# Two-layer adaptive FFN on 8 cores: weight piece 0 loaded ahead of tile 1's x, and two of its products ahead of tile 1's convolution, which gets its own PSUM tensor

## The chip, the cores and the metric

The kernel runs on one Trainium2 chip, on all 8 of its cores. Each core works alone on 8 of the 64 batches, with no exchange between cores. The metric is the device time of the slowest core in microseconds, as a median of several executions. Lower is better.

## The reference

Cut to what matters:

```python
def reference(x, cond, fside, ...):                       # x: (64, 64, 1024)
    # layer 0
    y = grouped_conv1d(x, w_conv, groups=4, taps=9)       # 64 channels -> 64 channels
    y = y + (cond @ c_weight.T)[:, :, None] + fside[None, :, None]
    base = y @ W0.T + b0                                  # 1024 x 1024
    g = top-2 of softmax(y @ W_router.T), normalised      # 8 experts
    x = x + base + 2 * experts(y, lora_A, lora_B, g)      # rank 16
    # layer 1
    y = attention-mixed 1x1 kernels(x, cond) + bias       # MLP on cond, softmax over 8 kernels
    base = y @ W1.T + b1
    g = softmax gate minus a learned threshold, clipped, normalised
    return x + base + 2 * experts(y, A_w, B_w, g)
```

## The kernel before

**Tiles.** A core's 8 batches of 64 channels are 4 tiles of 128 rows. Each tile goes through two layers, so there are 8 steps `n` (0 to 3 are layer 0 on tiles 0 to 3, and 4 to 7 are layer 1). Five engines each run one hand-written instruction list. Semaphores alone order them against each other.

**Split products.** Every large product is made with fp16 operands in three parts. An operand is split into a high part (ScalarE, a copy to fp16) and a low part (VectorE or GpSimd, the fp32 value minus the high part). TensorE then multiplies high by high, high by low and low by high. `SPLITS` numbers these 0, 1 and 2. Product 1 takes the weight's low part, and product 2 the activation's low part.

**Weights.** A layer's weights come as 8 pieces of 128 x 1160 (the 1024 output columns, 128 expert columns and the gate's columns) and one piece of expert weights. SyncE's DMA queue loads them into 6 staging buffers (`load_piece`). ScalarE makes the high part (`split_high`, L416) and VectorE the low part (`split_low`, L564). A staging buffer is loaded again once both parts of its old piece are made.

**Start of layer 0, where the change is.** TensorE runs five warm-up matmuls. Then `spread_band` (L978) makes the convolution's banded matrix, its high parts into `acc[0]` and its low parts into `gat[0]` and `gat[1]`. They are copied out by ScalarE (`band_high`, L501) and VectorE (`band_low`, L771). `split_x` splits the convolution input `xc`: the high part on ScalarE (L423), the low part on VectorE for tile 0 (L574) and on GpSimd for tile 1 (L321). `conv(n)` (L941) runs 24 matmuls of 128 columns for each half tile and writes to `mix`. Between the halves of tile 0 stands `context()` (L988), the sum of the conditioning term. Its operands are `cprodh` (ScalarE, L497) and `cprodl` (GpSimd, L342). VectorE turns it into `ctxb` (L783).

`lift(n)` (L592, VectorE) takes a half of the convolution out of PSUM, adds `ctxb` and writes `act32`. `high(n)` (L431, ScalarE) makes `ah`, and `input_low(n)` (L607, VectorE) makes `al`. A product `first(n, k, i)` is one gate matmul (L879) and two main matmuls (L885) of activation chunk `k` with weight piece `k`. The first product of a tile waits for both halves of `ah`, and the first product 2 for both halves of `al`.

All of `conv(0)` and `conv(1)` go to `mix`. So `conv(1)` waits for `lift(0)`, half by half. `acc[1]` holds the context sum at first and tile 1's sums later.

Of the kernel before, what the change touches and what calls it, by code (L numbers as in the profile page):

```python
# [8 lines left out]
ACT = mybir.ActivationFunctionType  # L9
# [3 lines left out]
P = 128  # L13
CORES = 8
BATCH, CH, L = 64, 64, 1024
NB = BATCH // CORES
# [3 lines left out]
HALF = L // 2  # L20
PH = 8
# [13 lines left out]
S_CONV = 4.0  # L35
# [29 lines left out]
def adaln_ffn(nc, x, x_conv, cond_t, conv_w, w_l0, lora_b0, b_l0, mlp_w, mlp_b2, kern, bias_k,  # L65
# [5 lines left out]
    with ExitStack() as ctx:  # L71
# [3 lines left out]
        def sem(name):  # L75
            return ctx.enter_context(nc.semaphore(name))
# [124 lines left out]
        s_aggl = sem("s_aggl")  # L201

        s_band_h = sem("s_band_h")
        s_band_l = sem("s_band_l")
        s_split_h = sem("s_split_h")
        s_split_l = sem("s_split_l")
        s_xh = [[sem(f"s_xh_{t}_{e}") for e in range(2)] for t in range(TILES)]
# [46 lines left out]
            return acc[(n + 1) % 2 if n == STEPS - 1 and c0 > HALF else n % 2][:, c0:c1]  # L254


        def half_of(tab, n, h):
            return tab[:, :, h * CH:(h + 1) * CH] if layer(n) == 0 else tab[:, h * KT // 2:(h + 1) * KT // 2, :]

# [9 lines left out]
        @block.sync  # L269
        def _(sp):  # L270
            def load_conv(t):
                if t >= 2:
                    for e in range(2):
                        sp.wait_ge(s_xh[t - 2][e], 1)
                        sp.wait_ge(s_xl[t - 2][e], 1)
                sp.dma_start(xc[:, t % 2, :, :], x_conv[t, :, :, :]).then_inc(s_xc[t], 16)

            def load_conv0(e):
                g0 = e * GROUPS
                sp.dma_start(xc[:, 0, g0:g0 + GROUPS, :], x_conv[0, :, g0:g0 + GROUPS, :]).then_inc(s_xc0[e], 16)  # L280

            def load_piece(p):
                if p >= STAGES:
                    sp.wait_ge(s_split_h, p - STAGES + 1)
                    sp.wait_ge(s_split_l, p - STAGES + 1)
                sp.dma_start(staged(p), pieces[p][0]).then_inc(s_piece[p], 16)

            def load_x(t):
                sp.dma_start(res[:, t, :], x[t * P:(t + 1) * P, :]).then_inc(s_x[t], 16)

            sp.dma_start(pair[0:CG, :, :], conv_w[:, PH - 2:PH - 2 + SPAN, :]).then_inc(s_pair[0], 16)
            load_conv0(0)
            load_conv0(1)
            load_conv(1)
            for p in range(LAYER_PIECES):
                load_piece(p)
            load_conv(2)
            load_x(0)
            for p in range(LAYER_PIECES, LAYER_PIECES + 3):
                load_piece(p)  # L300
            load_x(1)
            load_conv(3)
            for p in range(LAYER_PIECES + 3, LAYER_PIECES + 5):
                load_piece(p)
            sp.dma_start(kern_t[:, :, :], kern).then_inc(s_kern, 16)
            load_x(2)
            load_x(3)
            for p in range(LAYER_PIECES + 5, 2 * LAYER_PIECES):
                load_piece(p)
            parts = [(t, c0, c1) for t in range(TILES) for c0, c1 in out_parts(t)]  # L310
            for i, (t, c0, c1) in enumerate(parts):
                sp.wait_ge(s_o, i + 1)
                sp.dma_start(out[t * P:(t + 1) * P, c0:c1], res[:, t, c0:c1]).then_inc(s_out, 16)
            sp.wait_ge(s_out, 16 * len(parts))
# [98 lines left out]
        def _(act):  # L413
# [85 lines left out]
            def band_high(b):  # L499
# [2 lines left out]
                                     acc[0][:, b * HALF:(b + 1) * HALF].rearrange("p (q o) -> p q o", q=PH), ACT.Copy)\  # L502
                    .then_inc(s_band_h, 1)

            act.dma_start(pair[CG:2 * CG, :, :], conv_w[:, PH - 1:PH - 1 + SPAN, :]).then_inc(s_pair[1], 16)
            act.dma_start(cond[:, :], cond_t).then_inc(s_cond, 16)
            band_high(0)
            band_high(1)
            split_x(0, 0)
            context_high()  # L510
            split_x(0, 1)
            split_x(1, 0)
            split_x(1, 1)
            high(0)
            split_high(0)
            split_high(1)
            high(1)
            split_high(2)
# [42 lines left out]
        def _(dve):  # L561
# [16 lines left out]
            def lift(n, halves=(0, 1)):  # L578
# [8 lines left out]
                    dve.wait_ge(s_low, 2 * (n - 1))  # L587
                for h in halves:
                    dve.wait_ge(s_fill, 2 * n + h + 1)
                    part = mix[:, h * HALF:(h + 1) * HALF]  # L590
                    if layer(n) == 0:
                        nc.vector.tensor_tensor(  # L592
                            half_of(act32[:, n % 2], n, h).rearrange("p c (g o) -> p g c o", g=GROUPS),
# [172 lines left out]
                dve.wait_ge(s_pair_h, 1)  # L766
                low(pairs[0:2 * CG, 1, :, :], pair[:, :, :], pairs[0:2 * CG, 0, :, :], S_CONV, s_pair_l)

            def band_low(b):
                dve.wait_ge(s_band_mm, 2 + b + 1)  # L770
                nc.vector.tensor_copy(band[:, 1, PH * b:PH * (b + 1), :],  # L771
                                      gat[b][:, :].rearrange("p (q o) -> p q o", q=PH)).then_inc(s_band_l, 1)

            def side_bias():

# [3 lines left out]
            def context():  # L779

                dve.wait_ge(s_ctx_mm, 1)
                dve.wait_ge(s_fsc, 1)
                nc.vector.scalar_tensor_tensor(  # L783
                    out=ctxb[:, :, :], in0=acc[1][:, 0:NB * CH].rearrange("p (b o) -> p b o", b=NB), scalar=S_CONV,
                    in1=fsc[:, :].unsqueeze(1).broadcast_to([P, NB, CH]), op0=ALU.mult, op1=ALU.add)\
                    .then_inc(s_ctx, 1)

# [1 line left out]
            nc.vector.memset(pairs[4 * CG:P, :, :, :], 0.0).then_inc(s_pad[1], 1)  # L789
            pair_high()  # L790
            pair_low()
            band_low(0)
            band_low(1)
            split_x(0, 0)
            side_bias()
            split_x(0, 1)
            context()
            lift(0)
            input_low(0)
            lift(1, (0,))  # L800
            split_low(0)
            lift(1, (1,))
            split_low(1)
            input_low(1, (0,))
# [60 lines left out]
        def _(pe):  # L865
# [55 lines left out]
            def conv(n, halves=(0, 1)):  # L921

                for e in halves:
                    if n:
                        pe.wait_ge(s_lift, 2 * (n - 1) + e + 1)
                    for i, (a, b) in enumerate(SPLITS):
                        if a == 0:
# [6 lines left out]
                            pe.wait_ge(s_mlp_act, 5)  # L934
                        for win in range(2):
                            if n == 0:
                                pe.wait_ge((s_band_h, s_band_l)[b], win + 1)
                            for g in range(e * GROUPS, (e + 1) * GROUPS):

                                c0 = (g % GROUPS) * CG  # L940
                                m = nc.tensor.matmul(mix[:, g * P:(g + 1) * P], xp[:, n % 2, g, a, win:win + P],  # L941
                                                     band[:, b, PH * win:PH * (win + 1), c0:c0 + CG],
                                                     start=(i == 0 and win == 0 and g % GROUPS == 0),
                                                     stop=(i == 2 and win == 1 and g % GROUPS == GROUPS - 1))
# [38 lines left out]
            def context():  # L983

                pe.wait_ge(s_ones, 1)
                for i, (part, there) in enumerate(((cprodh, s_cprodh), (cprodl, s_cprodl))):
                    pe.wait_ge(there, 1)
                    m = nc.tensor.matmul(acc[1][:, 0:NB * CH], onesh[:, :], part[:, :, :].rearrange("p b o -> p (b o)"),  # L988
                                         start=(i == 0), stop=(i == 1))
                m.then_inc(s_ctx_mm, 1)  # L990

# [46 lines left out]
            conv(0, (0,))  # L1038
            context()
            conv(0, (1,))  # L1040
            conv(1)

            for n, k, i in ((0, 0, 0), (0, 0, 2), (0, 1, 0), (0, 0, 1), (0, 1, 2)):
                first(n, k, i)
            pe.wait_ge(s_ctx, 1)
            for n, k, i in ((1, 0, 0), (1, 0, 1), (0, 1, 1), (0, 2, 0), (1, 1, 0), (0, 2, 2), (1, 1, 1), (0, 2, 1),
                            (0, 3, 0), (1, 2, 0), (0, 3, 2), (0, 3, 1), (0, 4, 0)):
                first(n, k, i)
# [118 lines left out]
```

## Time and profile before

| | us |
|---|---|
| median of 3 runs | 135.89 (135.77 to 136.06) |
| the profiled execution, device time | 136.01 |
| its span, first to last instruction, slowest core (core 4) | 134.2 |
| spans of the 8 cores | 133.7 to 134.2 |
| TensorE busy, core 4 | 129.4 (96%) |
| VectorE busy | 91.0 (68%) |
| ScalarE busy | 50.6 (38%) |
| GpSimd busy | 34.6 (26%) |
| mean granted TensorE clock, core 4 (the other seven) | 0.998 (1.000) |

The span is shorter than the device time by 1.8 us, which lies ahead of the first instruction and behind the last. A matmul's end is modelled, so two rows of TensorE can overlap in the listing. The distance between the starts of rows is the safer measure of what it gets through.

### The profile page before, as it was taken

To read this page: it belongs to the slowest core of one execution; us is meant where nothing else is said; L and a number is where in the kernel's file an instruction comes from. 1 tells how busy PE (TensorE), PEld (TensorE's weight loads), DVE (VectorE), ACT (ScalarE), POOL (GpSimd) and SP (SyncE) were. 2 spreads that over 40 slices of the span, in tenths; PEclk is the share of its full clock that TensorE was granted. 3 is DMA by queue.
4 is the path that set the end of the run, shared out by engine and by line. 5 is a ranking of instruction groups with operands and counts; after the bars stand their busy time and mean duration, and the time that the engine had idled before them with its cause. 6 is when DMAs were issued, how large, how long until landed. Compare 5 with 4: busy or idle time off the path is not lost.

```text
span 134.2 us, 2565 instructions; the slowest of 8 cores (133.7 to 134.2 us)
## 1 busy us (share of the span) xinstructions
PE 129.4 (96%) x1013; PEld 74.3 (55%) x1013; DVE 91.0 (68%) x182; ACT 50.6 (38%) x85; POOL 34.6 (26%) x58
## 2 busy tenths in 40 slices
PE   6989999999999999999999999999999999999992
PEld 1458745546584647646446457456554646464562
DVE  3288998668897989997898598656570637145130
ACT  3465874997227625030954911304030103010000
POOL 6339887000020023050655054100620000000000
PEclk9999999999999999999999999999999999999999
DMA  3999999989999999959568868644388400022022
GB/s 95 193 273 290 305 327 306 289 327 309 310 330 260 286 358 261 235 138 166 177 122 203 132 112 194 134 73 156 88 134 89 154 11 0 0 100 61 0 78 78
DMA packets 7740, 24.01 MB, mean 179 GB/s; under 512 B 1200, under 2 KB 1584, under 8 KB 7728
## 3 DMA queue, kind: packets, MB, share of 16 engines
q1 hardware_dynamic: 5360, 17.17, 40.5%
q0 software_dynamic: 2192, 6.56, 25.4%
q8 instruction: 8, 0.13, 0.4%
q10 hardware_dynamic: 176, 0.11, 0.4%
q14 instruction: 4, 0.03, 0.1%
HBM read 19.51 MB, written 2.10 MB: 161 GB/s over the span
## 4 chain that ended last, share of the span: by engine, by line
PE 68%; DVE 15%; DMA 7%; issue 4%; ACT 3%; DVEq 0%; ACTq 0%; SPq 0%
PE acc L885 44%; PE acc L909 7%; DMA stage<-w_l_dram 7%; PE gat L879 6%; DVE w L564 4%; PE mix L960 3%; PE mix L941 2%; PE mix L1033 2%; DVE xc L748 2%; PE acc L978 2%; DVE xp L574 2%; DVE act L592 1%; PE gat L978 1%; DVE al L607 1%; ACT L463 1%
## 5 line engine op out<-in xcount | busy, mean ns | idle before, releaser
L885 PE MATMUL acc<-w,ah 128*128 128x512 f16 (+2 forms) x272 | 68.3, 367 | 0.0
L885 PE MATMUL acc<-w,al 128*128 128x512 f16 (+2 forms) x136 | 40.1, 366 | 0.0
L885 PEld LDWEIGHTS acc<-w,ah 128*128 128x128 f16 x272 | 24.5, 98 | 21.6
L564 DVE SCALAR_TENSOR_TENSOR w<-stage,w 128x1160 f16<-128x1160 f32 (+1 forms) x16 | 21.6, 1375 | 2.7 <-ACT w L416 2.6
L431 ACT ACTIVATE ah<-act 128x512 f16<-128x512 f32 x16 | 9.6, 629 | 30.7 <-DVE act L598 19.3
L885 PEld LDWEIGHTS acc<-w,al 128*128 128x128 f16 x136 | 12.7, 98 | 12.7
L416 ACT ACTIVATE w<-stage 128x1160 f16<-128x1160 f32 (+1 forms) x16 | 18.1, 1162 | 3.2 <-DMA stage<-w_l_dram 3.2
L879 PE MATMUL gat<-w,ah 128*128 128x136 f16 (+1 forms) x128 | 16.2, 223 | 0.0
L879 PEld LDWEIGHTS gat<-w,ah 128*128 128x128 f16 x128 | 10.8, 98 | 5.5 <-DVE w L564 0.5
L941 PE MATMUL mix<-band,xp 128*128 128x128 f16 x192 | 11.9, 219 | 0.7 <-DVE xp L574 0.4
L879 PE MATMUL gat<-w,al 128*128 128x136 f16 (+1 forms) x64 | 12.4, 223 | 0.0
L700 DVE SCALAR_TENSOR_TENSOR res<-acc,res 128x512 f32<-128x512 f32 (+2 forms) x9 | 5.4, 629 | 10.0 <-PE acc L909 10.0
L941 PEld LDWEIGHTS mix<-band,xp 128*128 128x128 f16 x192 | 11.0, 98 | 2.0 <-DVE xp L574 0.6
L379 POOL DMA_DIRECT2D res<-b_l_dram x4 | 3.7, 918 | 29.6 <-DVE res L684 29.6
L607 DVE TENSOR_TENSOR al<-act,ah 128x512 f16<-128x512 f32 x16 | 10.7, 699 | 0.8 <-ACT ah L431 0.6
L909 PE MATMUL acc<-lora,hwh 128*128 128x512 f16 (+2 forms) x34 | 8.5, 366 | 0.2 <-DVE hwl L564 0.2
L598 DVE SCALAR_TENSOR_TENSOR act<-mix,aggb 128x512 f32<-128x512 f32 x8 | 5.2, 686 | 4.9 <-PE mix L960 4.9
L386 POOL DMA_DIRECT2D x1s<-x1h x8 | 4.4, 562 | 12.8 <-ACT x1h L457 12.8
L879 PEld LDWEIGHTS gat<-w,al 128*128 128x128 f16 x64 | 6.4, 100 | 1.5
L450 ACT ACTIVATE hwh<-gat 128x128 f16<-128x128 f32 x8 | 2.2, 272 | 13.3 <-PE gat L919 13.3
L564 DVE SCALAR_TENSOR_TENSOR hwl<-gat,hwh 128x128 f16<-128x128 f32 x8 | 2.3, 285 | 6.4 <-ACT hwh L450 6.4
L386 POOL DMA_DIRECT2D x1s<-x1l x8 | 4.1, 522 | 9.2 <-DVE x1l L691 9.2
(122 smaller groups left out, 139.8 us busy)
## 6 DMA issues: line engine op xcount, KB each, us to landing
stage<-w_l_dram SPq DMA_DIRECT2D x8, 580.5 KB, 14.3
stage<-w_l_dram SPq DMA_DIRECT2D x8, 580.0 KB, 11.3
res<-b_l_dram POOLq DMA_DIRECT2D x8, 512.0 KB, 6.4
res<-x_dram SPq DMA_DIRECT2D x4, 512.0 KB, 16.4
out_dram<-res SPq DMA_DIRECT2D x7, 256.0 KB, 2.8
xc<-x_conv_dram SPq DMA_DIRECT2D x3, 516.0 KB, 9.4
stage<-lora_b_dram SPq DMA_DIRECT2D x2, 512.0 KB, 7.5
x1s<-x1h POOLq DMA_DIRECT2D x8, 128.0 KB, 4.2
```

The costliest lines, as they stand in the source:

```text
L386: pool.dma_start(x1s[batch_rows((e + part) % 2), t, e, :], (x1h, x1l)[part][batch_rows(e), :])\
L416: nc.scalar.activation(pieces[p][1], staged(p), ACT.Copy, scale=S_W).then_inc(s_split_h, 1)
L431: nc.scalar.activation(half_of(ah[:, n % 2], n, h), half_of(act32[:, n % 2], n, h), ACT.Copy)\
L564: return nc.vector.scalar_tensor_tensor(out=dst, in0=full, scalar=scale, in1=high, op0=ALU.mult, op1=ALU.subtract).then_inc(done, 1)
L598: nc.vector.scalar_tensor_tensor(out=half_of(act32[:, n % 2], n, h), in0=part.rearrange("p (j n) -> p j n", n=P), scalar=1.0 / S_AGG, in1= ...
L607: nc.vector.tensor_tensor(half_of(al[:, n % 2], n, h), half_of(act32[:, n % 2], n, h), half_of(ah[:, n % 2], n, h), ALU.subtract).then_inc ...
L700: nc.vector.scalar_tensor_tensor(out=res[:, t, cols], in0=sums(n, c0, c1), scalar=PSUM1, in1=res[:, t, cols], op0=ALU.mult, op1=ALU.add).t ...
L879: m = nc.tensor.matmul(gat[n % 2][:, 0:width], operand(n, a, k), w[:, k, b, L:L + width], start=(k == 0 and i == 0), stop=(k == KT - 1 and ...
L885: nc.tensor.matmul(sums(n, c0, c1), operand(n, a, k), w[:, k, b, c0:c1], start=(k == 0 and i == 0), stop=False)
L909: m = nc.tensor.matmul(sums(n, c0, c1), (hwh, hwl)[a][:, n % 2, :], lora[layer(n)][:, b, c0:c1], start=False, stop=(i == 2))
L941: m = nc.tensor.matmul(mix[:, g * P:(g + 1) * P], xp[:, n % 2, g, a, win:win + P], band[:, b, PH * win:PH * (win + 1), c0:c0 + CG], start= ...
L960: m = nc.tensor.matmul(mix[:, c0:c0 + CH], x1s[:, t, e, j * P:(j + 1) * P], part[:, e, t, :], start=(i == 0), stop=(i == 1))
```

## The change

- **DMA order.** SyncE's queue loads weight piece 0 ahead of tile 1's `xc`, not behind it.
- **TensorE.** After `conv(0)` it waits for `ctxb` and runs two products of piece 0 on tile 0, (0,0,0) and (0,0,2). Only then comes `conv(1)`. That convolution goes to `acc[1]`, not to `mix`, and no longer waits for `lift(0)`. The context sum moves from `acc[1]` to `gat[0]`, and waits until `gat[0]`'s band half has been copied out.
- **ScalarE.** It gets the copy of the second low band half (`band_low1`), from VectorE. `split_high(0)` and `high(0)` now stand ahead of tile 1's two `split_x`.
- **VectorE.** It loses that copy. `split_low(0)` stands ahead of both halves of `lift(1)`, not between them.
- **GpSimd.** Its list is unchanged. Its `split_x(1, e)` wait for ScalarE's.

```diff
             load_conv0(1)
+            load_piece(0)
             load_conv(1)
-            for p in range(LAYER_PIECES):
+            for p in range(1, LAYER_PIECES):
                 load_piece(p)
...
+            def band_low1():
+                act.wait_ge(s_band_mm, 4)
+                nc.scalar.activation(band[:, 1, PH:2 * PH, :], gat[1][:, :].rearrange("p (q o) -> p q o", q=PH),
+                                     ACT.Copy).then_inc(s_band_l[1], 1)
...
             context_high()
+            band_low1()
             split_x(0, 1)
+            split_high(0)
+            high(0)
             split_x(1, 0)
             split_x(1, 1)
-            high(0)
-            split_high(0)
             split_high(1)
...
-            band_low(0)
-            band_low(1)
+            band_low0()
             split_x(0, 0)
...
             input_low(0)
+            split_low(0)
             lift(1, (0,))
-            split_low(0)
             lift(1, (1,))
...
-                    if n:
+                    if n >= 2:
                         pe.wait_ge(s_lift, 2 * (n - 1) + e + 1)
...
+                pe.wait_ge(s_band_l[0], 1)
...
-                    m = nc.tensor.matmul(acc[1][:, 0:NB * CH], onesh[:, :], part[:, :, :].rearrange("p b o -> p (b o)"),
+                    m = nc.tensor.matmul(gat[0][:, 0:NB * CH], onesh[:, :], part[:, :, :].rearrange("p b o -> p (b o)"),
...
             conv(0, (1,))
+            pe.wait_ge(s_ctx, 1)
+            first(0, 0, 0)
+            first(0, 0, 2)
             conv(1)
-
-            for n, k, i in ((0, 0, 0), (0, 0, 2), (0, 1, 0), (0, 0, 1), (0, 1, 2)):
+            for n, k, i in ((0, 0, 1), (0, 1, 0), (0, 1, 2)):
                 first(n, k, i)
-            pe.wait_ge(s_ctx, 1)
```

TensorE from the context sum to the fourth product, before. The row of 72 is the second half of `conv(0)` (24) and all of `conv(1)` (48), and each product is one `gat` and two `acc` matmuls:

```order
L941 MATMUL mix<-band,xp 128x128 x24
L988 MATMUL acc<-cprodh,onesh 128x512
L988 MATMUL acc<-cprodl,onesh 128x512
L941 MATMUL mix<-band,xp 128x128 x72
L879 MATMUL gat<-w,ah 128x136
L885 MATMUL acc<-w,ah 128x512 x2
L879 MATMUL gat<-w,al 128x136
L885 MATMUL acc<-w,al 128x512 x2
```

The same place in the changed kernel:

```order
L950 MATMUL mix<-band,xp 128x128 x24
L998 MATMUL gat<-cprodh,onesh 128x512
L998 MATMUL gat<-cprodl,onesh 128x512
L950 MATMUL mix<-band,xp 128x128 x24
L888 MATMUL gat<-w,ah 128x136
L894 MATMUL acc<-w,ah 128x512 x2
L888 MATMUL gat<-w,al 128x136
L894 MATMUL acc<-w,al 128x512 x2
L950 MATMUL acc<-band,xp 128x128 x48
```

The 48 matmuls of `conv(1)` moved behind two products, and the context sum and `conv(1)` changed their PSUM tensors.

ScalarE from the first band copy to the second weight piece, before. `xp<-xc` are the high parts of x, `ah` the activation's and `w` the weight's:

```order
L501 ACTIVATE band<-acc 128x512 x2
L423 ACTIVATE xp<-xc 128x4x129
L497 ACTIVATE cprodh<-aggb 128x512
L423 ACTIVATE xp<-xc 128x4x129 x3
L431 ACTIVATE ah<-act 128x8x64 x2
L416 ACTIVATE w<-stage 128x1160 x2
```

The same place in the changed kernel:

```order
L505 ACTIVATE band<-acc 128x512 x2
L427 ACTIVATE xp<-xc 128x4x129
L501 ACTIVATE cprodh<-aggb 128x512
L511 ACTIVATE band<-gat 128x512
L427 ACTIVATE xp<-xc 128x4x129
L420 ACTIVATE w<-stage 128x1160
L435 ACTIVATE ah<-act 128x8x64 x2
L427 ACTIVATE xp<-xc 128x4x129 x2
L420 ACTIVATE w<-stage 128x1160
```

Tile 1's two `xp<-xc` now stand behind piece 0's high part and behind both halves of `ah`.

VectorE from the band copy to the second weight piece, before:

```order
L771 CAST band<-gat 128x512 x2
L574 TENSOR_TENSOR xp<-xc,xp 128x4x129
L777 TENSOR_SCALAR fsc<-cond 128x64
L574 TENSOR_TENSOR xp<-xc,xp 128x4x129
L783 SCALAR_TENSOR_TENSOR ctxb<-acc,fsc 128x512
L592 TENSOR_TENSOR act<-mix,ctxb 128x4x8x16 x2
L607 TENSOR_TENSOR al<-act,ah 128x8x64 x2
L592 TENSOR_TENSOR act<-mix,ctxb 128x4x8x16
L564 SCALAR_TENSOR_TENSOR w<-stage,w 128x1160
```

The same place in the changed kernel:

```order
L781 CAST band<-gat 128x512
L584 TENSOR_TENSOR xp<-xc,xp 128x4x129
L787 TENSOR_SCALAR fsc<-cond 128x64
L584 TENSOR_TENSOR xp<-xc,xp 128x4x129
L793 SCALAR_TENSOR_TENSOR ctxb<-gat,fsc 128x512
L602 TENSOR_TENSOR act<-mix,ctxb 128x4x8x16 x2
L617 TENSOR_TENSOR al<-act,ah 128x8x64 x2
L574 SCALAR_TENSOR_TENSOR w<-stage,w 128x1160
L602 TENSOR_TENSOR act<-acc,ctxb 128x4x8x16 x2
```

One band copy is gone, and the weight's low part stands right behind the two `al`, ahead of both halves of tile 1's lift.

## Rows read from the trace of the kernel before

**Rows 1.** Two stretches of core 4: length, busy time by engine, clock, DMA share

```profile
7.60:14.68 7.08, 6.36 (x101) 5.61 (x99) 6.38 (x12) 4.39 (x7) 5.66 (x9) 1.00 0.94 287
14.68:31.47 16.79, 16.74 (x107) 8.67 (x105) 13.91 (x14) 12.64 (x15) 7.24 (x12) 1.00 0.95 314
```

**Rows 2.** Core 4, TensorE in order of time: start, length, operation [idle before]

```profile
9.43 0.62 PE L941 MATMUL mix<-band,xp 128*128 128x128 f16 x8 [0.43 <-DVE xp L574]
...
11.99 2.85 PE L941 MATMUL mix<-band,xp 128*128 128x128 f16 x48 [0.17 <-DVE act L592]
14.68 0.22 PE L879 MATMUL gat<-w,ah 128*128 128x136 f16 x1
...
15.17 0.22 PE L879 MATMUL gat<-w,al 128*128 128x136 f16 x1
...
23.61 0.28 PE L996 MATMUL mix<-cond,mlp 128*128 128x8 f32 x2
```

**Rows 3.** Core 0, TensorE in order of time

```profile
6.99 1.11 PE L941 MATMUL mix<-band,xp 128*128 128x128 f16 x16
9.29 0.62 PE L941 MATMUL mix<-band,xp 128*128 128x128 f16 x8 [1.19 <-DVE xp L574]
...
10.18 1.50 PE L941 MATMUL mix<-band,xp 128*128 128x128 f16 x24
11.86 2.85 PE L941 MATMUL mix<-band,xp 128*128 128x128 f16 x48 [0.17 <-DVE act L592]
```

**Rows 4.** Core 0, VectorE in order of time

```profile
6.36 1.29 DVE L771 CAST band<-gat 128x512 f16<-128x512 f32 x2 [2.04 <-PE gat L978]
7.56 1.67 DVE L574 TENSOR_TENSOR xp<-xc,xp 128x516 f16<-128x516 f32 x1
```

**Rows 5.** Core 0, GpSimd in order of time

```profile
7.53 1.15 POOL L342 TENSOR_TENSOR cprodl<-aggb,cprodh 128x512 f16<-128x512 f32 x1 [1.04 <-ACT cprodh L497]
9.90 2.23 POOL L321 TENSOR_TENSOR xp<-xc,xp 128x516 f16<-128x516 f32 x2 [1.22 <-ACT xp L423]
```

**Rows 6.** Core 0, ScalarE in order of time

```profile
7.52 0.64 ACT L423 ACTIVATE xp<-xc 128x516 f16<-128x516 f32 x1
9.18 1.16 ACT L423 ACTIVATE xp<-xc 128x516 f16<-128x516 f32 x2 [1.02 <-DMA xc<-x_conv_dram]
```

**Rows 7.** Core 5, VectorE, then ScalarE, in order of time

```profile
7.14 0.69 DVE L574 TENSOR_TENSOR xp<-xc,xp 128x516 f16<-128x516 f32 x1
7.74 1.15 DVE L777 TENSOR_SCALAR fsc<-cond 128x64 f32<-128x64 f32 x1
...
9.42 0.68 DVE L783 SCALAR_TENSOR_TENSOR ctxb<-acc,fsc 128x512 f32<-128x512 f32 x1
10.13 1.29 DVE L592 TENSOR_TENSOR act<-mix,ctxb 128x512 f32<-128x512 f32 x2
...
10.85 1.23 ACT L431 ACTIVATE ah<-act 128x512 f16<-128x512 f32 x2 [0.25 <-DVE act L592]
```

**Rows 8.** Core 4, VectorE, then GpSimd, in order of time

```profile
8.46 0.91 DVE L574 TENSOR_TENSOR xp<-xc,xp 128x516 f16<-128x516 f32 x1
...
12.63 1.31 DVE L607 TENSOR_TENSOR al<-act,ah 128x512 f16<-128x512 f32 x2
...
16.35 1.43 DVE L564 SCALAR_TENSOR_TENSOR w<-stage,w 128x1160 f16<-128x1160 f32 x1
17.70 0.77 DVE L607 TENSOR_TENSOR al<-act,ah 128x512 f16<-128x512 f32 x1
...
16.70 1.22 POOL L364 TENSOR_SCALAR_AFFINE_SELECT rep<-rep 8x128 f32<-8x128 f32 x1
```

**Rows 9.** DMA issues of the whole run: count, KB, us to landing (median)

```profile
bk<-bias_k_dram POOLq DMA_DIRECT2D x1, 2.0 KB, 7.0
```

**Rows 10.** Core 4, the first weight piece alone: issue length and start, time to landing

```profile
L286 SPq DMA_DIRECT2D stage<-w_l_dram x1: 432/432/432, 2.6 to 2.6; - x1
...
DMA to landing us min/median/max: 8.7/8.7/8.7
```

More of the change, by code:

```diff
@@ L203, in adaln_ffn @@
         s_band_h = sem("s_band_h")
-        s_band_l = sem("s_band_l")
+        s_band_l = [sem(f"s_band_l{i}") for i in range(2)]
         s_split_h = sem("s_split_h")
@@ L254, in sums, with filled @@
             return acc[(n + 1) % 2 if n == STEPS - 1 and c0 > HALF else n % 2][:, c0:c1]
+        def filled(n):
+            return acc[1] if n == 1 else mix
         def half_of(tab, n, h):
@@ L589, in lift @@
                     dve.wait_ge(s_fill, 2 * n + h + 1)
-                    part = mix[:, h * HALF:(h + 1) * HALF]
+                    part = filled(n)[:, h * HALF:(h + 1) * HALF]
                     if layer(n) == 0:
@@ L767, in pair_low, with band_low0 @@
                 low(pairs[0:2 * CG, 1, :, :], pair[:, :, :], pairs[0:2 * CG, 0, :, :], S_CONV, s_pair_l)
[L769 to L772, printed above, removed]
+            def band_low0():
+                dve.wait_ge(s_band_mm, 3)
+                nc.vector.tensor_copy(band[:, 1, 0:PH, :],
+                                      gat[0][:, :].rearrange("p (q o) -> p q o", q=PH)).then_inc(s_band_l[0], 1)
             def side_bias():
@@ L783, in context @@
                 nc.vector.scalar_tensor_tensor(
-                    out=ctxb[:, :, :], in0=acc[1][:, 0:NB * CH].rearrange("p (b o) -> p b o", b=NB), scalar=S_CONV,
+                    out=ctxb[:, :, :], in0=gat[0][:, 0:NB * CH].rearrange("p (b o) -> p b o", b=NB), scalar=S_CONV,
                     in1=fsc[:, :].unsqueeze(1).broadcast_to([P, NB, CH]), op0=ALU.mult, op1=ALU.add)\
@@ L936, in conv @@
                             if n == 0:
-                                pe.wait_ge((s_band_h, s_band_l)[b], win + 1)
+                                pe.wait_ge(*((s_band_h, win + 1), (s_band_l[win], 1))[b])
                             for g in range(e * GROUPS, (e + 1) * GROUPS):
                                 c0 = (g % GROUPS) * CG
-                                m = nc.tensor.matmul(mix[:, g * P:(g + 1) * P], xp[:, n % 2, g, a, win:win + P],
+                                m = nc.tensor.matmul(filled(n)[:, g * P:(g + 1) * P], xp[:, n % 2, g, a, win:win + P],
                                                      band[:, b, PH * win:PH * (win + 1), c0:c0 + CG],
```

## The prediction

> **What bounds the kernel now.** Read the table of busy times by stretch first [rows 1]. From 14.68 to 31.47 us TensorE is busy for 16.74 of 16.79 us on core 4, at the full clock (1.00, the 2.4 GHz level). In the stretch ahead of it, 7.60 to 14.68, it is busy for only 6.36 of 7.08. So TensorE bounds the kernel from the first product on, and the spare time lies in front of it. Whatever moves the start of that dense run moves the end, unless something later has room.
>
> TensorE's rows in order of time show where the spare time is [rows 2, 3]. On core 4 the last 8 matmuls of the first half of tile 0's convolution wait 0.43 us for VectorE's low part of x, and `conv(1)` waits 0.17 us for the lift. On core 0 the first wait is 1.19 us. `conv(1)` itself takes 14.68 - 11.99 = 2.69 us, and two products start 0.49 us apart.
>
> I call F the time at which `conv(0)`, `conv(1)` and two products are all done, since the same work is left behind that point in both kernels. On core 4, F = 14.68 + 2 x 0.49 = 15.66 [rows 2]. On core 0 it is 11.86 + 2.69 + 0.98 = 15.53 [rows 3].
>
> **The change, part by part.** The gain first. Without the second band copy, VectorE's low part of x for the first half starts about 0.6 us earlier, half of 1.29 [rows 4]. On core 0 that is 6.96, ahead of GpSimd's `cprodl` at 7.53 [rows 5]. This order matters. Begun at 7.56, just behind `cprodl`, the same operation took 1.67 us, and on core 5, begun ahead, 0.69 [rows 4, 7]. The difference is the wait for GpSimd's end at 8.68. So VectorE's part is done at 7.65 and no longer at 9.23, and `cprodl` starts at 7.65 and ends at 8.8. ScalarE's new band copy lies behind `cprodh`, about 7.4 to 8.0, and pushes the high part of x's second half from 7.52 to about 7.9, ending at 8.55 [rows 6]. TensorE then finishes half 0 at 8.7, the context sum at 9.1 (when `cprodl` is there), and half 1 (24 matmuls, 1.34 us by half of 2.69) at about 10.5. Before, that was 10.18 + 1.50 = 11.68 [rows 3]. `conv(0)` ends 1.1 us earlier.
>
> Now the cost. The next thing is no longer `conv(1)`, which was ready. It is a product, which needs `ctxb`, both lifts, both `ah` and piece 0. Core 5 shows this chain with VectorE as early as it will now be [rows 7]: `ctxb` starts at 9.42, the two lifts at 10.13, `ah` at 10.85 and ends at 12.08. Piece 0 takes the place of tile 1's x in the queue. That x landed at 9.18 on core 0 [rows 6]. The piece is 580 KB against 516, so it lands near 9.4, and its high part (516 columns take 0.64 us on ScalarE, so 1160 take at most 1.4) is done by 10.8, inside the wait for the lift. On core 4 the piece landed at 2.6 + 8.7 = 11.3 before [rows 10], so tile 1's x now lands about then, which nothing waits for. The first product thus starts at about 12.15. The second needs both `al`. The second `al` starts when the second `ah` ends, at 12.1, and takes about 0.7 (1.31 for the pair, overlapped, [rows 8]), so both are there at about 12.85. `conv(1)` starts at 13.34, not at 11.86, and without a further wait F = 13.34 + 2.69 = 16.03. That is 0.5 later than core 0's 15.53. TensorE exchanged 1.36 us of waits for about 2.3.
>
> A further wait is likely. Tile 1's high parts of x (1.16 us for two, [rows 6]) now stand behind `ah` on ScalarE, done at 12.65 and 13.2. GpSimd's two low parts took 2.23 us at 9.90 [rows 5]. They now start at about 12.8, when VectorE wants to make piece 0's low part, about 1.4 us with both inputs in SBUF. The two engines shut each other out there: a 0.29 us kind of GpSimd operation took 1.22 at 16.70, until VectorE's weight split of 16.35 ended, and VectorE's next operation took 0.77 [rows 8]. So they take turns. GpSimd runs 12.8 to 13.9, VectorE to 15.3, and GpSimd's second part ends at 16.4. Half 1 of `conv(1)` needs that for its last 8 matmuls (0.45 us), so F = 16.9. If VectorE goes first, the parts end at 15.25 and 16.4, with the same F. If GpSimd does both at once, they end at 15.0, but the low part of piece 0 ends at 16.3 and tile 1's lift, behind it on VectorE, at 17.6. The first product of tile 1 needs that lift plus 0.6 us of `ah`, so it starts at 18.2, as late as with F = 16.8. I take 16.9, a slip of 1.4 on such a core.
>
> The metric is the slowest of eight cores. Where the band matrix is late, as on core 4 (0.91 us for the first low part, from 8.46, again behind `cprodl`), the early copy gains nothing. Both `al` then end at 12.63 + 1.31 = 13.94 as before [rows 8], `conv(1)` starts at 14.4, and the parts of x follow: F is 17.1 to 18.0, a slip of 1.4 to 2.3. I take 1.6 for the slowest core, a little above the typical 1.4.
>
> **Behind F.** All weight bytes ahead of piece 1 are the same, so later pieces land when they did. The DMA share is already 0.95 [rows 1], and a slightly earlier return of the first staging buffer brings nothing. GpSimd's small loads for the MLP stand behind its two parts of x, and so move from about 12.2 to 16.4. The last lands 7.0 us after its issue [rows 9], near 24.6. TensorE asks for them at 23.61 [rows 2] plus 1.4 = 25.0, so 0.4 us of cover remain; without it that wait adds directly. The new wait for `s_ctx` costs nothing, since the products' own waits end later. The context sum's wait for the copy of `gat[0]` (7.05) is over before it starts.
>
> **The sum.** Against the profiled execution: 136.01 + 1.6 = 137.6. The median of the runs lies 0.12 below that execution, so I predict 137.5.
>
> **The rivals.** About 0.2% (0.3 us) is what a measurement can tell from no change.
> 1. My forecast, F later by 1.2 to 2.4: 137.0 to 138.3. Chance 0.68.
> 2. The same without the turns of GpSimd and VectorE, F = 16.0 to 16.3 on the slowest core: 136.3 to 136.7. For it speaks that the parts of x and the weight split might miss each other by a few tenths; against it that both are released by the same `ah`. Chance 0.14.
> 3. The small MLP loads land after TensorE asks, and each 0.1 us beyond the cover adds itself, on top of 1: about 138.2. Chance 0.05.
> 4. The granted clock falls. Before, core 0 stood 1.19 us idle and kept 2.4 GHz (its mean granted clock is 1.000). Now there are idle stretches of 1.7, 0.25 and 0.9 us close together. At the 1.2 GHz level `conv(1)` would take twice 2.69, so the time would be about 137.5 + 2.7 = 140.2, or half of it, 138.8, if the clock recovers midway. Chance 0.05.
> 5. Not slower: the early copy pulls the chain far enough. The point of decision is the end of both `al`: `conv(1)` must start 0.49 behind it, so F stays at 15.66 only if `al` ends by 12.48, with no wait inside `conv(1)`. My best core gives 12.85. If it ended at 11.8, F would be 0.7 us earlier, 135.2. Against it: the chain hangs on `cprodl` ending at 8.8, which the early copy makes later, not earlier. Chance 0.04 for that and 0.04 for no change, 135.9, where both halves cancel.
>
> In a sentence apart for rival 4: the Trainium skill, "TensorE: Matmul & The Clock Gate", Part 1, says that the default state is throttled and that activity releases it, so idle time can bring the slow level back. By that rule the time would be that of rival 4; the trace of before, with 1.19 us idle at clock 1.00, gives it little.
>
> **How the numbers follow.** Slower holds 0.68 + 0.14 + 0.05 + 0.05 = 0.92, the same 0.04, faster 0.04. The range takes in rival 2's middle and rivals 1 and 3: 136.5 to 138.5. What lies outside is half of rival 2, rival 4 and rival 5, about 2 in 10.
>
> **What the profile of the changed kernel would show.** `conv(0)` ends near 10.5 on most cores, where it was 11.7. TensorE then idles until about 12.2. The pair of `al` ends near 12.9 or later, and `conv(1)` starts at 13.3 or later. GpSimd's two parts of x lie at 12.8 to 16.4, one of them or the weight split stretched to over 2 us, and TensorE waits inside `conv(1)` for the second. From there on TensorE is dense, and each later row is later by 1.2 to 2.3 us. The prediction is wrong if `conv(1)` starts before 12.8, if the dense run meets a wait later that was there before and shrinks, or if the clock falls.

## The result, and the profile after

| | before | changed |
|---|---|---|
| median of 5 runs | 135.89 us (135.74 to 136.06) | 137.49 us (137.03 to 137.61) |
| ratio, 95% interval | | 1.0092 (1.0061 to 1.0123) |
| profiled execution | 136.01 us | 137.53 us |
| span of the slowest core | 134.2 us (core 4) | 135.7 us (core 5) |
| granted clock | 1.000, core 4 0.998 | 1.000 on all cores |

The change makes the kernel 0.92% slower. The medians differ by 1.6 us, the profiled executions by 1.52 and their spans by 1.5. Executions in which most or all cores of one die showed a lower clock stay out of the ratios: one of the kernel before (159.53 us), one in experiment 8 (158.55) and one in experiment 4 (138.79).

Begin with the busy times by stretch, as in [rows 1], for core 5, now the slowest. The columns are length, then busy time of TensorE, its weight loads, VectorE, ScalarE and GpSimd, then clock, DMA share and GB/s.

```profile
7.60:17.41 9.81, 7.47 (x107) 6.06 (x105) 7.52 (x11) 6.48 (x10) 5.18 (x5) 1.00 0.95 310
17.41:34.20 16.79, 16.66 (x116) 9.18 (x114) 13.72 (x18) 12.77 (x16) 10.29 (x16) 1.00 0.92 289
```

The dense stretch is nearly as dense as it was: 16.66 of 16.79 us, where core 4 before had 16.74. Nearly all that grew lies ahead of it. There TensorE is idle for 9.81 - 7.47 = 2.34 us, where it was 7.08 - 6.36 = 0.72 [rows 1].

What it waits for is in the waits of TensorE on core 5 over the whole run (engine, line, for what: us in total, times, longest).

```profile
PE gat L888 <- ACT ah L435: 1.6, 1, 1.6
...
PE acc L950 <- POOL xp L325: 0.6, 1, 0.6
```

The same two places in TensorE's rows in order of time, core 5. The columns are start, length, operation and, in brackets, the idle time before with what ended it. They answer to [rows 2].

```profile
12.71 0.22 PE L888 MATMUL gat<-w,ah 128*128 128x136 f16 x1 [1.55 <-ACT ah L435]
...
13.43 0.22 PE L888 MATMUL gat<-w,al 128*128 128x136 f16 x1
...
13.92 1.06 PE L950 MATMUL acc<-band,xp 128*128 128x128 f16 x16
15.62 1.96 PE L950 MATMUL acc<-band,xp 128*128 128x128 f16 x32 [0.64 <-POOL xp L325]
17.41 0.22 PE L888 MATMUL gat<-w,ah 128*128 128x136 f16 x1
```

F, the point with both convolutions and two products done, is 17.41. It was 15.66 on the slowest core before. The slip at F is 1.75, and 1.5 of it is left at the end of the span.

On seven of the eight cores TensorE's wait inside `conv(1)` comes ahead of its last 8 matmuls. Core 0 shows it. These rows answer to [rows 3].

```profile
8.31 0.84 PE L950 MATMUL mix<-band,xp 128*128 128x128 f16 x12 [0.93 <-ACT band L511]
...
9.42 1.50 PE L950 MATMUL mix<-band,xp 128*128 128x128 f16 x24
12.46 0.22 PE L888 MATMUL gat<-w,ah 128*128 128x136 f16 x1 [1.54 <-ACT ah L435]
...
13.68 2.40 PE L950 MATMUL acc<-band,xp 128*128 128x128 f16 x40
16.33 0.62 PE L950 MATMUL acc<-band,xp 128*128 128x128 f16 x8 [0.26 <-POOL xp L325]
16.79 0.22 PE L888 MATMUL gat<-w,ah 128*128 128x136 f16 x1
```

The second half of `conv(0)` starts at 9.42, 0.76 us ahead of [rows 3]. That is the gain. `conv(1)` starts at 13.68, where it was 11.86, 1.82 us later. That is the cost. F is 16.79 where it was 15.53, a slip of 1.26.

VectorE, GpSimd and ScalarE of the same core, in order of time, show who feeds these products:

```profile
10.35 1.31 DVE L602 TENSOR_TENSOR act<-mix,ctxb 128x512 f32<-128x512 f32 x2
11.73 1.31 DVE L617 TENSOR_TENSOR al<-act,ah 128x512 f16<-128x512 f32 x2
12.96 2.32 DVE L574 SCALAR_TENSOR_TENSOR w<-stage,w 128x1160 f16<-128x1160 f32 x1
```

```profile
12.92 3.35 POOL L325 TENSOR_TENSOR xp<-xc,xp 128x516 f16<-128x516 f32 x2 [3.92 <-ACT xp L427]
```

```profile
9.74 1.17 ACT L420 ACTIVATE w<-stage 128x1160 f16<-128x1160 f32 x1 [0.95 <-DMA stage<-w_l_dram]
11.07 1.25 ACT L435 ACTIVATE ah<-act 128x512 f16<-128x512 f32 x2 [0.16 <-DVE act L602]
12.22 1.15 ACT L427 ACTIVATE xp<-xc 128x516 f16<-128x516 f32 x2
```

The lift ends at 11.66, `ah` at 12.32, `al` at 13.04. TensorE can begin its first product only at the end of `ah` and the second only at the end of `al`. Meanwhile `conv(1)`, which needs none of it, stands behind in its list. Its own operand comes late as well: ScalarE makes the high parts of tile 1's x from 12.22 on. From 12.96 VectorE's weight split and GpSimd's two parts of x stretch each other. The split takes 2.32 us and the pair 3.35, where the pair took 2.23 in [rows 5].

On core 5 the meeting goes the other way round. VectorE, GpSimd and ScalarE there, in order of time:

```profile
12.00 1.29 DVE L617 TENSOR_TENSOR al<-act,ah 128x512 f16<-128x512 f32 x2
13.21 1.36 DVE L574 SCALAR_TENSOR_TENSOR w<-stage,w 128x1160 f16<-128x1160 f32 x1
```

```profile
13.47 3.18 POOL L325 TENSOR_TENSOR xp<-xc,xp 128x516 f16<-128x516 f32 x2 [4.15 <-ACT xp L427]
```

```profile
12.75 1.16 ACT L427 ACTIVATE xp<-xc 128x516 f16<-128x516 f32 x2 [0.19 <-DMA xc<-x_conv_dram]
```

VectorE begins first, at 13.21, and takes 1.36 us. GpSimd's pair takes 3.18, so its first part has to wait for VectorE's end, and TensorE waits 0.64 us after 16 matmuls for that part.

On cores 2, 3, 4 and 7 something else holds the first product. ScalarE stands waiting for piece 0, between 1.50 and 1.87 us, and `ah` is behind it in ScalarE's list. Core 4:

```profile
9.84 1.17 ACT L420 ACTIVATE w<-stage 128x1160 f16<-128x1160 f32 x1 [1.83 <-DMA stage<-w_l_dram]
10.91 1.13 ACT L435 ACTIVATE ah<-act 128x512 f16<-128x512 f32 x2
```

The lift on core 4 starts at 9.57. On core 0 `ah` starts 0.72 us behind the start of the lift, so here it could have started at about 10.3 (an estimate). The weight's high part costs it 0.6 us. On core 2 the same working gives 0.3, on core 3 it gives 0.34, and on core 7 it gives 0.65. So the new places of piece 0 in the queue and in ScalarE's list add to the products' chain on half of the cores, though not on core 5, which sets the time.

### The profile page after: what moved, and what is told of

It reads as the page before. It is cut to its first block, busy times and chain, and to the rows that moved or that the text cites. A ratio compares the mean times of both kernels' runs of the same rounds, so it can differ in the third digit from the quotient of the medians.

```text
span 135.7 us, 2563 instructions; the slowest of 8 cores (134.4 to 135.7 us)
## 1 busy us (share of the span) xinstructions
PE 129.4 (95%) x1013; PEld 74.4 (55%) x1013; DVE 91.3 (67%) x181; ACT 51.3 (38%) x86; POOL 37.2 (27%) x58
## 4 chain that ended last, share of the span: by engine, by line
PE 74%; DVE 10%; DMA 7%; issue 3%; POOL 2%; SPq 1%; ACT 1%; DVEq 0%; ACTq 0%
PE acc L894 52%; DMA xc<-x_conv_dram 7%; PE gat L888 7%; PE acc L918 7%; PE mix L969 3%; PE mix L950 2%; DVE w L574 2%; DVE xc L758 2%; POOL xp L325 2%; PE acc L950 1%; DVE xp L584 1%; DVE res L694 1%; DVE x1l L701 1%; SPq L283 1%; PE gat L928 1%
## 5 line engine op out<-in xcount | busy, mean ns | idle before, releaser
L888 PEld LDWEIGHTS gat<-w,ah 128*128 128x128 f16 x128 | 10.8, 98 | 6.9 <-issue 2.3
L950 PE MATMUL mix<-band,xp 128*128 128x128 f16 x144 | 8.9, 219 | 0.1
L950 PEld LDWEIGHTS mix<-band,xp 128*128 128x128 f16 x144 | 8.3, 98 | 0.8 <-ACT band L511 0.2
```

Source lines behind the costliest of these rows:

```text
L888: m = nc.tensor.matmul(gat[n % 2][:, 0:width], operand(n, a, k), w[:, k, b, L:L + width], start=(k == 0 and i == 0), stop=(k == KT - 1 and ...
L950: m = nc.tensor.matmul(filled(n)[:, g * P:(g + 1) * P], xp[:, n % 2, g, a, win:win + P], band[:, b, PH * win:PH * (win + 1), c0:c0 + CG], ...
```

## The experiments

Each kernel was measured beside the kernel before on the same chip. The first four share one chip and one set of runs of the kernel before (median 136.07), the last four another chip and another set (136.13). So two experiments are compared by their ratios to the kernel before. The added matmuls of zeros, in the two kernels that have them, go to a bank that `conv(1)` overwrites. None of the kernels leaves out any of the computation.

**1. The convolution ahead of the products again.** This is the changed kernel with `conv(1)` back in front, and ScalarE's and VectorE's lists in the order of before. The early band copy, the new bank and the new DMA order stay.

```diff
+            conv(1)
             pe.wait_ge(s_ctx, 1)
             first(0, 0, 0)
             first(0, 0, 2)
-            conv(1)
-            for n, k, i in ((0, 0, 1), (0, 1, 0), (0, 1, 2)):
+            for n, k, i in ((0, 1, 0), (0, 0, 1), (0, 1, 2)):
...
             split_x(0, 1)
-            split_high(0)
-            high(0)
             split_x(1, 0)
             split_x(1, 1)
+            high(0)
+            split_high(0)
```

> The changed kernel with conv(1) ahead of the two products again, and with ScalarE's and VectorE's orders of before; the new DMA order, the band copy on ScalarE and the own PSUM tensors stay. My theory (the products' chain of context sum, lift, high and low parts is what conv(1) now waits behind): conv(1) starts when tile 1's x has its high part, about 12.0 to 12.6, ends near 15.0, and F (conv(0), conv(1) and two products done) is 15.5 to 16.0, so 135.7 to 136.2 us, ratio to before about 1.000. Rival, the swap of piece 0 and tile 1's x costs most of it: F stays above 16.7 and the ratio near 1.009.

Measured: 137.68 us (137.46 to 138.09), ratio 1.0116 (1.0082 to 1.0149). My theory, that the place of the products alone makes the loss, fell. TensorE's rows on core 3, then ScalarE's. The row of 16.27 is the third product, that of 17.25 the fourth, and that of 18.60 the first of tile 1:

```profile
12.07 3.38 PE L950 MATMUL acc<-band,xp 128*128 128x128 f16 x48 [0.96 <-ACT xp L427]
...
16.27 0.22 PE L888 MATMUL gat<-w,ah 128*128 128x136 f16 x1
...
17.25 0.23 PE L888 MATMUL gat<-w,ah 128*128 128x136 f16 x1 [0.33 <-DVE w L574]
...
18.60 0.22 PE L888 MATMUL gat<-w,ah 128*128 128x136 f16 x1 [0.20 <-ACT ah L435]
```

```profile
11.37 1.16 ACT L427 ACTIVATE xp<-xc 128x516 f16<-128x516 f32 x2 [2.40 <-DMA xc<-x_conv_dram]
```

With piece 0 ahead of it in the queue, tile 1's x reaches ScalarE at 11.37, where it was 9.18 in [rows 6]. `conv(1)` then waits for x itself. That start, 12.07, is only 0.2 us behind the 11.86 of [rows 3], since the early copy and the own bank had made room. The rest of the loss comes from what hangs on the late x further on. `conv(1)` is done after 3.2 us and not 2.69, because GpSimd's low parts of x come late too. F is 16.27. The fourth product waits 0.33 us for the weight's low part, and tile 1's first one 0.20 for its `ah`. That one starts at 18.60, where the eight cores before had it at 17.04 to 17.40. So the swap of the two loads is enough for the loss, with the products behind `conv(1)`. On one core in two of six executions the clock fell as well (core 0 of the profiled one: mean 0.987). The other four executions, 137.46 to 137.68, are as slow as the changed kernel without that.

**2. The early band copy alone**, on the kernel before.

```diff
             context_high()
+            band_low1()
             split_x(0, 1)
...
-            band_low(0)
-            band_low(1)
+            band_low0()
```

> The kernel before with one part of the change: the second low band copy on ScalarE. The early front ends about 0.9 us earlier where VectorE's part of x no longer stands behind GpSimd (conv(1) starts near 11.0, F near 14.6). My theory (behind it piece 1 isn't there until about 14.2 plus 1.2 of its high part, as on cores 1 and 5 before, which waited 0.64 and 0.95 us there): the gain is taken back at the third product, 135.6 to 135.9 us, ratio 0.998 to 1.000. Rival, TensorE bounds all behind F: 0.9 us gained, 135.0, ratio 0.993.

Measured: 135.84 us (135.47 to 136.07, 12 runs), ratio 0.9974 (0.9952 to 0.9995). TensorE, core 0:

```profile
10.65 3.01 PE L946 MATMUL mix<-band,xp 128*128 128x128 f16 x48 [0.17 <-DVE act L598]
...
15.34 0.23 PE L884 MATMUL gat<-w,ah 128*128 128x136 f16 x1 [0.70 <-ACT w L416]
```

`conv(1)` starts at 10.65 and not at 11.86, a lead of 1.2 us. At the third product TensorE waits 0.70 us for the next weight piece, and a part of the lead is gone.

**3. The early band copy and the bank of its own**, with the old order on every engine and queue.

```diff
+        def filled(n):
+            return acc[1] if n == 1 else mix
...
-                    if n:
+                    if n >= 2:
                         pe.wait_ge(s_lift, 2 * (n - 1) + e + 1)
```

> The kernel before with two parts of the change: the band copy on ScalarE, and conv(1) in acc[1] without the wait for the lift (context sum in gat[0]); all orders of before. conv(1) starts when conv(0) ends, near 10.5, F near 14.2. My theory: the same wait for piece 1 takes it back, the third product starts at 15.3 to 15.6, 135.6 to 135.9 us, ratio 0.998 to 1.000. Rival, TensorE bounds: 134.6 us, ratio 0.990.

Measured: 135.84 us (135.23 to 136.32, 12 runs), ratio 0.9974 (0.9949 to 0.9999). TensorE on core 2, the slowest, then ScalarE:

```profile
10.30 2.84 PE L949 MATMUL acc<-band,xp 128*128 128x128 f16 x48
...
14.80 0.23 PE L887 MATMUL gat<-w,ah 128*128 128x136 f16 x1 [0.64 <-ACT w L419]
...
27.58 0.39 PE L1010 MATMUL mix<-h,mlp 128*128 128x8 f32 x2 [0.38 <-ACT h L466]
```

```profile
13.57 1.17 ACT L419 ACTIVATE w<-stage 128x1160 f16<-128x1160 f32 x1 [0.66 <-DMA stage<-w_l_dram]
```

F is 14.0 on this core, 1.6 us earlier than before, and the time falls by only 0.26%. The lead runs into the landing of weight piece 1 (ScalarE waits 0.66 for it) and into ScalarE's part of the small network (0.38). So what the change adds for a gain is worth about 0.35 us, and by the interval anything from 0 to 0.7. Experiments 2 and 3 are the only kernels here below the kernel before, both by so little that their intervals end just short of 1.

Experiments 1 and 3 differ in the order of the loads and in nothing else. Between them lie 1.4%, which is what the swap of the loads costs in this setting.

**4. Tile 1's low parts of x on VectorE**, so that GpSimd and VectorE don't meet. Otherwise the changed kernel. The first piece of the diff is GpSimd's list, the second VectorE's.

```diff
-            split_x(1, 0)
-            split_x(1, 1)
...
             input_low(0)
+            split_x(1, 0)
+            split_x(1, 1)
             split_low(0)
```

> The changed kernel with tile 1's two low parts of x made by VectorE (0.69 us each), between tile 0's al and piece 0's low part, and not by GpSimd. My theory (0.26 to 0.64 us of wait inside conv(1) come from GpSimd and VectorE shutting each other out): that wait goes, F is 0.3 to 0.6 us earlier, 137.0 us, ratio 1.006. Rival, the wait only moves to piece 0's low part, 1.3 us later on VectorE: no change, ratio 1.009.

Measured: 138.49 us (137.73 to 138.79), ratio 1.0162 (1.0124 to 1.02). Neither theory foresaw it. The spans by core show where (span, mean granted clock):

```profile
core 3: 136.7 us, clock 0.988
core 4: 134.7 us, clock 1.000
```

Seven cores are at 134.4 to 135.0, where the changed kernel's eight were at 134.4 to 135.7. Core 3 lost 2 us. TensorE there in order of time, and below it core 3's granted clock in stretches of one microsecond (third figure from the right):

```profile
12.71 0.22 PE L888 MATMUL gat<-w,ah 128*128 128x136 f16 x1 [1.60 <-ACT ah L433]
...
13.54 0.22 PE L888 MATMUL gat<-w,al 128*128 128x136 f16 x1 [0.19 <-DVE al L615]
...
14.05 4.46 PE L950 MATMUL acc<-band,xp 128*128 128x128 f16 x48
```

```profile
14.00:15.00 1.00, 1.00 (x10) 0.95 (x9) 1.00 (x3) 0.67 (x1) 0.86 (x3) 0.51 0.94 326
...
16.00:17.00 1.00, 1.00 (x12) 1.00 (x11) 0.24 (x2) 0.00 (x0) 0.86 (x3) 0.50 0.95 330
17.00:18.00 1.00, 1.00 (x17) 1.00 (x15) 0.61 (x1) 0.36 (x1) 0.64 (x2) 0.79 1.05 383
```

The 48 matmuls took 4.46 us, where the other cores need 2.84, because the clock stood at 0.50, the 1.2 GHz level, from about 14 us until past 17. At least one core fell in five of the six executions. The sixth, in which none did, took 137.73 us, still no less than the changed kernel. On core 0 of the profiled execution TensorE had been idle for 1.53 and 0.16 us, nearly as on core 3, and its clock stayed.

**5. The products ahead of the convolution, with the old order of loads.** ScalarE's order is that of before too, and eight matmuls of zeros lie in TensorE's gap. VectorE's list is still the changed one.

```diff
-            load_piece(0)
             load_conv(1)
-            for p in range(1, LAYER_PIECES):
+            for p in range(LAYER_PIECES):
...
-            split_high(0)
-            high(0)
             split_x(1, 0)
             split_x(1, 1)
+            high(0)
+            split_high(0)
...
             conv(0, (1,))
+            for _ in range(8):
+                nc.tensor.matmul(acc[1][:, 0:HALF], warm[:, 0:P], warm, start=True, stop=True)
             pe.wait_ge(s_ctx, 1)
```

> The changed kernel with the DMA order of before (tile 1's x ahead of piece 0) and ScalarE's order of before; the two products stay ahead of conv(1). Eight matmuls of zeros (1.7 us, into acc[1]) fill TensorE's idle time behind conv(0), so that its clock is not in question; their result is overwritten. Theory A (products ahead of conv(1) cost by themselves, since their chain ends later than x is ready): piece 0's high part ends near 13.2, the products run 13.3 to 14.3, conv(1) to 17.0, F = 17.0, 137.5 us, ratio 1.010. Theory B (the swap is what costs): F below 16.0, ratio below 1.003.

Measured: 137.73 us (137.53 to 137.76), ratio 1.0104 (1.008 to 1.0128), the clock full on all cores. TensorE, core 0:

```profile
13.73 0.22 PE L887 MATMUL gat<-w,ah 128*128 128x136 f16 x1 [0.89 <-ACT w L419]
...
14.71 2.84 PE L949 MATMUL acc<-band,xp 128*128 128x128 f16 x48
17.39 0.22 PE L887 MATMUL gat<-w,ah 128*128 128x136 f16 x1
```

The first product waits 0.89 us for piece 0's high part, so the zeros ahead of it delay nothing. So the products' place is enough for the loss too, without the swap of loads.

**6. GpSimd's pair ahead of VectorE's weight split**, by a wait of VectorE. Otherwise the changed kernel.

```diff
             input_low(0)
+            for e in range(2):
+                dve.wait_ge(s_xl[1][e], 1)
             split_low(0)
```

> The changed kernel with one wait more: VectorE makes piece 0's low part only when both of GpSimd's low parts of tile 1's x are there. If the two engines shut each other out, GpSimd's pair takes 2.2 us again and not 3.3, the wait inside conv(1) is gone, and conv(1) ends near 16.4 where it ended at 16.8 (a core with early rows). But piece 0's low part ends near 16.5, tile 1's lift behind it near 17.7 and its first product waits until 18.3: TensorE gets nothing back, 137.3 to 137.6 us, ratio 1.009. Rival, only conv(1)'s end counts: 137.0, ratio 1.006. Second rival, no such lock: GpSimd's pair still takes 3.3 us.

Measured: 137.46 us (137.37 to 138.25), ratio 1.0098 (1.0066 to 1.0129). GpSimd, then TensorE, core 0:

```profile
12.91 2.28 POOL L325 TENSOR_TENSOR xp<-xc,xp 128x516 f16<-128x516 f32 x2 [4.14 <-ACT xp L427]
```

```profile
13.74 2.84 PE L952 MATMUL acc<-band,xp 128*128 128x128 f16 x48
...
18.65 0.22 PE L890 MATMUL gat<-w,ah 128*128 128x136 f16 x1 [0.30 <-ACT ah L435]
```

The pair is back at 2.28 us and the wait inside `conv(1)` is gone. A wait of 0.30 us for tile 1's `ah` takes its place, since VectorE's work is later now. The time is the same. In one of the six executions, that of 138.25 us, one core's clock fell (mean 0.987).

**7. Experiment 4 with five matmuls of zeros in the gap.**

```diff
             conv(0, (1,))
+            for _ in range(5):
+                nc.tensor.matmul(acc[1][:, 0:HALF], warm[:, 0:P], warm, start=True, stop=True)
             pe.wait_ge(s_ctx, 1)
```

> The kernel of e4 (tile 1's low parts of x on VectorE) with five matmuls of zeros of 512 columns (1.1 us, into acc[1], overwritten later) in TensorE's idle time behind conv(0). In e4 the granted clock of core 3 was 0.51 to 0.50 from 14 to 17 us, and its span 136.7 us against 134.4 to 135.0 on the others. Theory: idle time brought the clock down; with the filler no core drops, all spans are 134.4 to 135.1, 136.9 us, ratio 1.006. Rival, the drop has another cause (power or temperature of the denser work behind): some core still shows 0.987, 138.5 us, ratio 1.016.

Measured: 137.15 us (136.96 to 137.51), ratio 1.0066 (1.0041 to 1.0091). TensorE, core 0:

```profile
10.40 1.24 PE L1052 MATMUL acc<-x1l 128*128 128x512 f16 x5
12.10 0.22 PE L888 MATMUL gat<-w,ah 128*128 128x136 f16 x1 [0.46 <-ACT ah L433]
...
13.39 2.84 PE L950 MATMUL acc<-band,xp 128*128 128x128 f16 x48
```

All cores kept the full clock in all six executions. Against experiment 4 the ratio fell from 1.0162 to 1.0066, 1.3 us. That the zeros did this is likely but not shown, since experiment 4 ran on the other chip. On the chip of this experiment the clock fell in one of the six executions of experiment 6, which has the same gap and no zeros, and in none of experiment 5, which has zeros.

Against the changed kernel the ratio fell from 1.0092 to 1.0066, about 0.3 us. The clock was full in both, so this is what the meeting of GpSimd and VectorE costs; the intervals overlap, so its size is rough.

**8. Cashing the lead of experiment 3:** the small network's first Gelu one weight piece earlier on ScalarE.

```diff
-            for p in range(3, 7):
+            for p in range(3, 6):
                 split_high(p)
             hidden0()
+            split_high(6)
             split_high(7)
```

> The kernel of e3 (band copy on ScalarE, own PSUM tensors, orders of before) with the first Gelu and its table load (1.28 us) ahead of piece 6's high part and not behind it. In e3 the slowest core lost its 0.6 us of lead at 27.6 (a wait of 0.38 us for that Gelu) and at 30.0 (piece 7's low part, 0.25 us). Theory: ScalarE has 1.1 us of idle time ahead of piece 6, so both waits shrink and the slowest core gains 0.2 to 0.5: 135.4 us, ratio 0.995. Rival, piece 6's high part is now late by 0.4 us at its own product: no change from e3, 0.997, or back to 1.000.

Measured: median 136.44 us, ratio 1.0006 (0.9986 to 1.0026), 12 runs. TensorE, core 5, the slowest:

```profile
26.79 0.23 PE L888 MATMUL gat<-w,ah 128*128 128x136 f16 x1 [0.22 <-ACT w L419]
...
34.48 0.33 PE L928 MATMUL gat<-ident,hw 128*128 128x128 f32 x1 [0.54 <-DVE hw L624]
```

The wait for `h` is gone, and others, 0.22 and 0.54 us, stand in its place. Experiment 3's gain doesn't grow, and may be gone: the two intervals overlap, so that isn't settled.

**The four orders together**, all with the early band copy and the bank of its own:

| | old order of loads | piece 0 ahead of tile 1's x |
|---|---|---|
| `conv(1)` first | 0.9974 (experiment 3) | 1.0116 (experiment 1) |
| two products first | 1.0104 (experiment 5) | 1.0092 (the change) |

Divided by experiment 3's ratio, each edit alone costs 1.3 to 1.4% and both together 1.2%, no more than either. The rows suggest why: both hold back the same 48 matmuls, so the two delays overlap. `conv(1)` starts at 10.30 on core 2 with neither edit. It starts at 12.07 on core 3 for lack of x, at 14.71 on core 0 for lack of products and weights with the old loads, and at 13.68 with both. Tile 1's first product, which needs `conv(1)`, starts at 18.42 to 19.04 in experiment 1 (without the core whose clock fell), at 18.86 to 19.38 in experiment 5, and at 17.84 to 19.18 with both.

The four aren't single edits throughout. The two on the lower line also have the new place of VectorE's `split_low(0)`, and the changed kernel has ScalarE's new order besides. Neither of these was run alone.

## Why the prediction was right, and where its steps were off

The time was forecast as 137.5 and came out as 137.49. The sum, 136.01 + 1.6, stands against 137.53 of the profiled execution. The direction and the chain that makes the loss were right. That the figure fits this closely is luck: some steps missed, and on core 0 two misses cancel.

- **What bounds the kernel.** This held for a delay. The stretch behind F is nearly as dense, and the slip at F, 1.75 on the slowest core, comes through as 1.5. It doesn't hold for a lead (experiments 2 and 3), and the trace of before showed that already. Core 5 had F at 14.55, 1.1 us ahead of core 4, and at that point waited for the next weight piece:

```profile
15.66 0.23 PE L879 MATMUL gat<-w,ah 128*128 128x136 f16 x1 [0.95 <-ACT w L416]
```

  Its span was 134.0 us, and core 4's 134.2.
- **The gain in `conv(0)`** was forecast as 1.1 us. By the starts of its second half it is 0.76 on core 0 (9.42 for 10.18). The mis-sized term is "TensorE then finishes half 0 at 8.7". TensorE waited 0.93 us there for the new band copy on ScalarE, and the context sum starts at 8.99. Over all cores the second half starts at 8.64 to 9.65, where it was 9.12 to 10.50.
- **The products' chain** was forecast in the right order, with the first product released by `ah` and the second by `al`. On cores 0 and 5 it was too early, 12.15 for 12.46 and 12.71, because its start hangs on that same context sum. `conv(1)` was put at 13.34 and starts at 13.68 and 13.92. On this term the sum was 0.3 to 0.6 us short.
- **Piece 0** was to land near 9.4, with its high part "done by 10.8, inside the wait for the lift". On cores 0 and 5 it was covered so. On cores 3, 4 and 7 the high part ended at 11.0 to 11.6, and there and on core 2 it held `ah` back by 0.3 to 0.65 us.
- **GpSimd and VectorE in turns** was right as a mechanism, and both orders that it named occur. On core 0 GpSimd goes first: VectorE's split ends at 15.28 (forecast 15.3), GpSimd's pair at 16.27 (16.4). On core 5 VectorE goes first (13.21, 1.36 us, undisturbed). But the forecast F of 16.9 holds 0.87 us beyond 13.34 + 2.69 for this wait, and on core 0 it was 16.79 - 13.68 - 2.69 = 0.42. `conv(1)` started later, so the same end of the pair is met with less idle time. This is the miss that cancels the one before: F = 16.79. "If VectorE goes first ... with the same F" missed too. On core 5 it's the first part that TensorE waits for, with 32 matmuls still behind it. The wait took 17.41 - 13.92 - 2.69 = 0.80 us.

  The Trainium skill, "SBUF — State Buffer", section "SBUF: two separate sides", calls the port pair that these two engines share an exclusive lock: against a GpSimd operation that reads SBUF, a VectorE operation with two inputs in SBUF locks it too, and the one that comes second blocks for the whole instruction. The trace agrees: the split, which has two such inputs, takes 2.32 us against 1.36 undisturbed, 0.96 more, close to one GpSimd operation of 1.1. With VectorE made to wait, GpSimd's pair takes 2.28 and not 3.35 (experiment 6).
- **The slowest core.** "Where the band matrix is late, the early copy gains nothing. Both `al` then end at 13.94" failed as a step. On core 5 the band was late, but `al` ended at 12.00 + 1.29 = 13.29. Its excess over core 0 in F is a `conv(1)` 0.24 later and 0.38 more of waiting inside it. The figure of 1.6 for the slowest core fitted all the same, by luck and not by its reason.
- **"Tile 1's x now lands about then, which nothing waits for."** As a row this held: ScalarE waited for it 0.19 us on core 5 and not at all on core 0. As a reason it was incomplete. Experiment 1 shows that nothing waits only because the products stand ahead. With `conv(1)` in front, the late x alone gives the whole loss. The prediction put all of the cost on the products' chain, with GpSimd's and VectorE's turns behind it. It is one of two sufficient causes.
- **The small network's loads** kept more cover than forecast, 1.9 us and not 0.4. The last was issued on core 5 at 17.84 and took this long to land, in the row of that load:

```profile
DMA to landing us min/median/max: 5.8/5.8/5.8
```

  That is 23.6, and TensorE asks at 25.56. Rival 3 is out.
- **The clock.** All cores of the changed kernel's profiled execution are at 1.000, so rival 4 is out as its explanation. Experiments 1, 4 and 6 show that it was not far: there it fell on single cores, in experiment 4 at about 2 us each. The chance of 0.05 rested on the kernel before alone, and for kernels this close it looks low.
- **Rival 5, not slower.** The early copy does give a lead, but only 0.26% of it reaches the end (experiments 2 and 3), and `al` at 13.04 is well behind the 12.48 that it needed.

What stays open is why core 3's clock fell in experiment 4 and core 0's did not, with idle stretches that differ by less than 0.1 us each. The length of the stretches alone doesn't explain it. Core 7 of the changed kernel stood idle for 2.08 and 0.16 us and kept 1.000.

## What to carry to other kernels

Before an operation is moved ahead on the engine that sets the time, look up when its own last operand is ready, and compare that with what now stands in front. Here 48 matmuls that were ready at 11.9 in the kernel before were put behind two products that were ready at 12.5 and 13.2. Do the same for a queue of loads: the swap of two DMAs alone cost as much as the swap on TensorE. And in this kernel a lead ahead of a stretch that runs at the pace of arriving weights was mostly lost on the way (1.6 us became about 0.3), while a delay passed on nearly in full (1.75 became 1.5). The two may not be set off against each other.

## What the runs showed of the chip that I had not expected

The clock of a single core fell to the 0.50 level after early idle stretches of 1.6 and 0.19 us (experiment 4, core 3) and in one of 2.42 us (experiment 1, core 0). In experiment 4 it stayed there from about 14 us until past 17. It costs that core 2 us, and the slowest of eight cores sets the time, so five of six executions were hit. With 1.24 us of matmuls of zeros in that gap the clock stayed at 1.000 in all six (experiment 7, on another chip). A stretch as long isn't enough by itself: core 5 of experiment 1 stood idle for 2.26 us and kept 1.000.

The Trainium skill, "TensorE: Matmul & The Clock Gate", Part 1, says that the throttled state is the default and activity lifts it. The runs agree in direction: both falls whose traces were read came with such an idle stretch. But most cores with nearly the same stretch didn't fall.
